# Minus the row maximum as two rows of the contraction of the attention scores, and a new order of calls

## The diff under test

The contraction of the shifted scores has 98 rows for 96. On the query side, rows 96 and 97 hold the high and low part of minus the row maximum divided by 1024; on the key side both rows hold 1024, written once by GpSimd at the start. The transposed maximum therefore has to arrive on partitions 96 and 97, laid out head by head over 1024 columns: eight transposes of two columns each for one transpose of 16 columns, and a copy of 2 x 1024 for one of 16 x 128. The selector products, twelve in each unit, are gone, and so are `selc` and its load. The calls of TensorE, ScalarE, VectorE, GpSimd and the DMA queue stand in a new order. Cut to its core:

```diff
+MAX_UNIT = 1024.0
-            qx.append(w[0:96, 0:2048].bitcast(F16).rearrange("p (h q) -> p h q", q=P))
+            qx.append(w[0:98, 0:2048].bitcast(F16).rearrange("p (h q) -> p h q", q=P))
...
-            kx.append(keys[0:96, b].bitcast(F16).rearrange("p (h q) -> p h q", q=P))
+            kx.append(keys[0:98, b].bitcast(F16).rearrange("p (h q) -> p h q", q=P))
...
-        nm2 = sb("nm2", [P, 2, 16], BF16)
-        nmr = sb("nmr", [16, 2, P], BF16)
+        nm2 = sb("nm2", [P, 2, 16], F16)
...
-        ps_m = ps_z[0:16, 0:64].bitcast(BF16)
+        ps_m = ps_z[96:98, :].bitcast(F16).rearrange("p (h q) -> p h q", q=P)
...
+        def head_rows(t, hd, rows=96):
+            return t[0:rows, 2 * hd:2 * hd + 2].rearrange("p T q -> p (T q)")
+        def half_rows(t, hd, T, rows=96):
+            return t[0:rows, 2 * hd + T]
...
# DMA queue
-                for dst, src in ((identb, c_identb), (maskc, c_mask), (selc, c_sel)):
+                for dst, src in ((identb, c_identb), (maskc, c_mask)):
...
+            load_ident()
             load_guides()
-            load_ident()
+            load_biases()
             load_x(0)
             load_x(1)
-            load_ctx(0)
-            load_taps()
             load_window()
             stage(0)
+            load_ctx(1)
+            load_ctx(0)
             load_masks()
-            load_ctx(1)
-            load_biases()
             stage(1)
             stage(2)
+            load_taps()
...
# GpSimd
+            def key_rows():
+                prep.link(pool.memset(keys[96:98, :, :].rearrange("p b w -> p (b w)").bitcast(F16), MAX_UNIT))
...
# ScalarE
             def att_rowmax(u):
+                b, q = divmod(u, QUADS)
                 act.wait_ge(d_mt, u + 1)
-                wait(act, d_st, 3 * (u - 1))
-                copy(nmr[:, u % 2], ps_m).then_inc(d_mh, 1)
+                copy(qx[b][96:98, 8 * q:8 * q + 8], ps_m).then_inc(d_mh, 1)
...
# VectorE, att_negmax
-                ts(nm2[:, u % 2, 0:8], nmax[:, u % 2], -1.0, None, ALU.mult).then_inc(d_nh, 1)
+                ts(nm2[:, u % 2, 0:8], nmax[:, u % 2], -1.0 / MAX_UNIT, None, ALU.mult).then_inc(d_nh, 1)
...
# TensorE, att_maxT
-                pe.transpose(ps_m, nm2[:, u % 2], identb[:]).then_inc(d_mt, 1)
+                for T in range(2):
+                    for g in range(4):
+                        j = 4 * T + g
+                        last = pe.transpose(ps_m[:, 2 * g + T], nm2[:, u % 2, j::8], identh[:], tile_position=(0, 96))
+                last.then_inc(d_mt, 1)
...
# TensorE, att_shifted
-                def less(dst, T, g, start):
-                    row = 4 * T + g
-                    mm(dst, selc[:, row:row + 1].to_broadcast([16, P]), nmr[:, u % 2], start=start, stop=False,
-                       skip_group_check=True)
...
-                    for g in range(2):
-                        for T in range(2):
-                            less(bank[:, g, T * P:(T + 1) * P], T, 2 * s + g, g == T == 0)
-                    mm(bank[:, :, 0:P], identb[:], m.to_broadcast([P, 2, P]), start=False, stop=False,
+                    mm(bank[:, :, 0:P], identb[:], m.to_broadcast([P, 2, P]), start=True, stop=False,
                        skip_group_check=True)
                     for g in range(2):
                         hd = 4 * q + 2 * s + g
-                        last = mm(bank[:, g], half_rows(kx[b], hd, 0), head_rows(qx[b], hd), start=False, stop=g == 1,
+                        last = mm(bank[:, g], half_rows(kx[b], hd, 0, 98), head_rows(qx[b], hd, 98), start=False, stop=g == 1,
                                   skip_group_check=True)
...
-                    for g in range(4):
-                        less(bank[:, g], 1, g, g == 0)
...
# TensorE, one stretch of its list of calls
+            heads_q(0, 0, 0)
+            heads_q(0, 0, 1)
             heads_k(1, 1, 0)
             heads_k(1, 1, 1)
-            heads_q(0, 0, 0)
-            heads_q(0, 0, 1)
+            att_scores(0, 0)
+            att_scores(0, 1)
+            proj_x1T(1, 0)
+            att_scores(0, 2)
             heads_q(0, 1, 0)
             heads_q(0, 1, 1)
-            proj_x1T(1, 0)
-            att_scores(0, 0)
+            att_scores(1, 0)
+            att_maxT(0)
             proj_x1T(1, 1)
-            att_scores(0, 1)
-            att_scores(0, 2)
-            att_scores(1, 0)
             att_scores(1, 1)
-            att_maxT(0)
+            att_scores(1, 2)
             att_shifted(0, 0)
```

More of the change, by code:

```diff
@@ L33, in decoder_layer @@
 def decoder_layer(nc, x, xn, ctxT, G, WqT, WkT, WvT, WpT, biases, w1T, cw, cb, w2T,
-                  c_ident, c_identb, c_mask, c_band, c_row, c_sel, c_bsel, c_bm, out):
+                  c_ident, c_identb, c_mask, c_band, c_row, c_bsel, c_bm, out):
     B, S, D = x.shape
@@ L245, in link @@
                 self.eng.wait_ge(self.s, self.k)
[L247 to L251, removed]
+        def head_rows(t, hd, rows=96):
+            return t[0:rows, 2 * hd:2 * hd + 2].rearrange("p T q -> p (T q)")
+        def half_rows(t, hd, T, rows=96):
+            return t[0:rows, 2 * hd + T]
         def tile_rows(t, tile, g):
-            return t[:, 16 * tile:16 * tile + 16, 64 * g:64 * g + 64].rearrange("p h (s i) -> p s h i", i=8)
+            return t[0:96, 16 * tile:16 * tile + 16, 64 * g:64 * g + 64].rearrange("p h (s i) -> p s h i", i=8)
         def slots(bank):
@@ L282, in decoder_layer @@
         PV_NORM, PV_GT = 3, 5
-        PG_LEN, PG_ONES, PG_IDENT = 4, 5, 6
+        PG_LEN, PG_ONES, PG_IDENT = 5, 6, 7
         WV_SUM, WV_SCALE = 1, 3
@@ L483, in ctx_low @@
                 last.then_inc(b_clo[b], 1)
+            key_rows()
             exponents()
@@ L487, in _ @@
             all_ones()
-            unit_half()
             lengths(0)
@@ L495, in _ @@
             rstd_traj(0)
+            unit_half()
+            split_low(2)
+            ctx_low(1)
             weights(1)
-            ctx_low(1)
-            split_low(2)
             rstd_traj(1)
@@ L608, in proj_high @@
                     act.wait_ge(b_pe[b], PART[kind] + t + 1)
+                    act.wait_ge(v_pe[b], 1)
                     copy(x1T[b][:, 0, 2 * t:2 * t + 2], ps_t[b][:, t].rearrange("p (t s) -> p t s", t=2)
@@ L745, in _ @@
             guide_parts()
+            squares(0)
             diff_high(0)
-            squares(0)
             traj_tanh(0)
+            diff_high(1)
             squares(1)
@@ L751, in _ @@
             traj_exp(0)
-            diff_high(1)
+            bias_high()
             ctx_high(0)
@@ L755, in _ @@
             weights_high(0)
+            split_high(0)
+            own_high(1)
+            window_high(0)
             ctx_high(1)
[L757 to L760, removed]
             traj_exp(1)
@@ L765, in _ @@
             split_high(3)
+            proj_high("k", 0, 0)
+            window_high(1)
+            weight_mean(0)
+            proj_high("k", 0, 1)
             traj_norm(0)
[L767 to L770, removed]
             proj_high("x", 0, 0)
@@ L773, in _ @@
             heads_even("k", 0, 0)
+            heads_even("k", 0, 1)
             weight_mean(1)
-            heads_even("k", 0, 1)
             proj_high("k", 1, 0)
+            proj_high("k", 1, 1)
             traj_norm(1)
-            proj_high("k", 1, 1)
             heads_even("k", 1, 0)
             weight_mean(2)
-            weight_mean(3)
             proj_high("q", 0, 0)
             proj_high("q", 0, 1)
+            heads_even("q", 0, 0)
             heads_even("k", 1, 1)
-            heads_even("q", 0, 0)
+            weight_mean(3)
+            proj_high("x", 1, 0)
             heads_even("q", 0, 1)
-            proj_high("x", 1, 0)
+            att_rowmax(0)
             proj_high("x", 1, 1)
-            att_rowmax(0)
             att_exp(0, 0)
@@ L797, in _ @@
             att_exp(1, 2)
+            att_high(0)
             quantise(0)
@@ L800, in _ @@
             quantise(2)
+            att_evict(1)
             att_rowmax(2)
@@ L808, in _ @@
             att_exp(2, 2)
-            quantise(3)
             att_rowmax(3)
-            att_high(0)
             heads_even("q", 1, 1)
             att_exp(3, 0)
+            quantise(3)
             att_exp(3, 1)
             att_evict(2)
-            att_high(1)
             att_exp(3, 2)
@@ L820, in _ @@
             att_rowmax(4)
+            att_high(1)
+            att_high(2)
             weight_mean(5)
-            att_high(2)
             att_high(3)
@@ L825, in _ @@
             weight_mean(7)
+            mid_norm(0, 0)
             att_exp(4, 0)
-            mid_norm(0, 0)
             att_exp(4, 1)
@@ L836, in _ @@
             att_exp(5, 1)
+            att_rowmax(6)
             att_exp(5, 2)
@@ L839, in _ @@
             x_transposed(0, 1)
-            att_rowmax(6)
+            att_evict(5)
             quantise(4)
-            att_evict(5)
-            up_centre(0, 0)
             att_exp(6, 0)
             att_exp(6, 1)
```

(156 more changed lines are left out.)

9 lines of the change are left out of this document (removed).

## The program it belongs to

```python
x = layernorm(x + trajectory_attention(x, guidance))
# cross attention, k = v = ctx
qh = (q @ Wq.T + bq).reshape(B, 16, 256, 32)      # a plain reshape: a head mixes token chunks
kh = (k @ Wk.T + bk).reshape(B, 16, 256, 32)
vh = (v @ Wv.T + bv).reshape(B, 16, 256, 32)
scores = einsum('bhqd,bhkd->bhqk', qh, kh) / sqrt(32)
scores = where(causal, -inf, scores)
attn = softmax(scores)                             # exp(s - max(s)) / sum
out = einsum('bhqk,bhkd->bhqd', attn, vh).reshape(B, 256, 512) @ Wp.T + bp
x = layernorm(x + out)
x = layernorm(x + ffn(x))      # quantised 512 -> 2048, 3-tap convolution, SiLU, quantised 2048 -> 512
```

## Where the time went without the edit

| | us |
|---|---|
| median of 3 runs | 236.74 (235.94 to 237.32) |
| profiled execution | 235.1 |
| its span, slowest of 8 cores | 233.3 |
| TensorE (PE) busy | 188.0 (81%) |
| VectorE (DVE) busy | 154.3 (66%) |
| ScalarE (ACT) busy | 151.4 (65%) |
| GpSimd (POOL) busy | 55.6 (24%) |
| chain that ended last | PE 65%, DVE 22%, ACT 5%, DMA 3% |

### Its profile

The page is one execution under the profiler, slowest core; times in us unless marked ns, Lnnn a source line. Parts: engine busy times, 40 slices in busy tenths (PEclk is TensorE's granted clock), DMA queues, the critical chain, the costliest instruction groups (busy, mean ns, idle before and its releaser), DMA issues.

```text
span 233.3 us, 3873 instructions; the slowest of 8 cores (227.6 to 233.3 us)
## 1 busy us (share of the span) xinstructions
PE 188.0 (81%) x1490; PEld 120.5 (52%) x1490; DVE 154.3 (66%) x300; ACT 151.4 (65%) x215; POOL 55.6 (24%) x85
## 2 busy tenths in 40 slices
PE   0358479999999989999999799999865995197470
PEld 0245344576475755647655487765653894033230
DVE  0666858246513565675567863778799999997952
ACT  3444969573865632798997758887688458570552
POOL 0221585991810000000223000104400003401432
PEclk9999679999999985999999959999997999559996
DMA  5999945315050000059600000000000000000022
GB/s 140 301 261 272 276 162 181 117 63 180 4 174 8 0 0 3 0 195 313 217 0 4 0 3 0 4 0 3 0 0 0 3 1 0 0 3 0 0 90 90
DMA packets 9026, 17.89 MB, mean 77 GB/s; under 512 B 1064, under 2 KB 2600, under 8 KB 8496
## 3 DMA queue, kind: packets, MB, share of 16 engines
q1 hardware_dynamic: 9008, 17.65, 23.8%
HBM read 16.60 MB, written 1.05 MB: 76 GB/s over the span
## 4 chain that ended last, share of the span: by engine, by line
PE 65%; DVE 22%; ACT 5%; DMA 3%; issue 2%; SPq 1%; POOL 0%; DVEq 0%; POOLq 0%
DVE work L1131 7%; PE ps_o L1578 5%; PE ps_y L1436 5%; PE ps_f L1640 5%; PE ps_y L1535 4%; PE ps_f L1659 4%; DMA work<-in_xn 3%; DVE parts L1140 3%; DVE parts L1157 3%; PE ps_f L1608 2%; PE ps_f L1457 2%; PE ps_o L1418 2%; PE ps_x L1608 2%; PE ps_z L1418 2%; PE ps_f L1366 2%; PE ps_x L1366 2%
## 5 line engine op out<-in xcount | busy, mean ns | idle before, releaser
L440 POOL TENSOR_TENSOR parts<-oT,parts 128x256 f16<-128x256 f32 x8 | 6.2, 784 | 83.4 <-ACT parts L524 83.4
L1068 DVE TENSOR_REDUCE nmax<-ps_x 128x2 f32<-128x512 f32 (+1 forms) x24 | 15.9, 685 | 9.9 <-PE ps_x L1511 5.1
L448 POOL TENSOR_TENSOR work<-work,on 128x1024 f32<-128x1024 f32 x3 | 8.1, 2698 | 42.3 <-ACT on L524 42.3
L1131 DVE SCALAR_TENSOR_TENSOR work<-ps_f,taps,work 128x255 f32<-128x255 f32 x32 | 13.7, 476 | 6.6 <-ACT work L698 6.2
L394 POOL TENSOR_TENSOR sm<-sm,halves 128x1 f32<-128x1 f32 (+1 forms) x14 | 10.6, 756 | 31.2 <-DVE sm L946 21.5
L1640 PE MATMUL ps_f<-ctxb,w 128*128 128x256 f16 x128 | 15.2, 273 | 2.9 <-DVE work L1131 2.9
L534 ACT ACTIVATE junk8a<-rawb 128x2048 int8<-128x2048 f32 x8 | 15.2, 1900 | 2.7 <-DMA rawb<-in_w1T 2.7
L1659 PE MATMUL ps_f<-w,work 128*128 128x512 fp8e4 x32 | 10.1, 486 | 7.9 <-ACT work L524 7.9
L540 ACT ACTIVATE q8a<-rawb,wsc 128x2048 int8<-128x2048 f32 x8 | 15.7, 1991 | 0.0
L1640 PEld LDWEIGHTS ps_f<-ctxb,w 128*128 128x128 fp8e4 x128 | 12.1, 98 | 5.4 <-DVE work L1131 3.4
L1140 DVE TENSOR_REDUCE parts<-work 128x256 f32<-128x3072 f32 (+1 forms) x4 | 14.5, 3674 | 0.0
(11 more groups left out here) (267 smaller groups left out, 491.4 us busy)
## 6 DMA issues: line engine op xcount, KB each, us to landing
rawb<-in_w1T SPq DMA_DIRECT2D x4, 1024.0 KB, 5.4
rawb<-in_w2T SPq DMA_DIRECT2D x4, 1024.0 KB, 6.5
xin<-in_x SPq DMA_DIRECT2D x2, 512.0 KB, 7.5
work<-in_xn SPq DMA_DIRECT2D x2, 512.0 KB, 8.8
ctxb<-in_ctxT SPq DMA_DIRECT2D x2, 512.0 KB, 9.9
rawb<-in_WkT SPq DMA_DIRECT2D x1, 1024.0 KB, 12.7
rawb<-in_WvT SPq DMA_DIRECT2D x1, 1024.0 KB, 9.4
rawb<-in_WqT SPq DMA_DIRECT2D x1, 1024.0 KB, 12.9
```

The costliest lines, as they stand in the source:

```text
L1068: dve.tensor_reduce(dst, ps_x[:, (3 * u + s) % 2].rearrange("p (g k) -> p g k", g=heads), AX.X, ALU.max).then_inc(d_mx, 1)
L1131: last = stt(dst, src, taps[:, ht, tap:tap + 1], dst, ALU.mult, ALU.add)
```

## Timing with the edit

Faster: a run takes 2.7% less time than it did.

| | before | after |
|---|---|---|
| median, us | 236.34 (4 runs, 234.8 to 237.32) | 229.85 (4 runs, 229.45 to 230.21) |
| span of the slowest core, us | 233.3 | 227.6 |
| span of the fastest core, us | 227.6 | 225.0 |
| mean span of the 8 cores, us | 231.0 | 226.4 |
| PE / DVE / ACT / POOL busy, us | 188.0 / 154.3 / 151.4 / 55.6 | 177.7 / 153.7 / 157.4 / 65.2 |

The ratio is 0.9731, 95% interval 0.9674 to 0.9788: the change makes the kernel faster by 6.5 us, where 2.5 were forecast. The first thing to see is that in the profiled executions the slowest core gains 5.7 us and the fastest 2.6, although all run the same instructions.

A forecast was written before the change was run, and what follows sets the result against it. The prediction took TensorE to bound the attention, with ScalarE close behind. Products of 7.9 us less transposes of about 3.3 gave about 4.8 us net; about half, some 2.5 us, should remain: 234.2 us, range 229.5 to 239.0.

The forecast's parts named there:

- TensorE bounds the attention: In the attention of the two sequences TensorE was taken as the bound, busy 10.00 and 9.94 of 10.00 us.
- The net saving of TensorE, 4.8 us of products less transposes: In the attention, 96 removed selector products (7.9 us) less 56 added transposes (about 3.3 us) save TensorE about 4.8 us.
- The transposes' price: On TensorE in the attention, 0.058 us for each of 56 added transposes, about 3.3 us in all.
- The products' 0.08 us each: On the attention's chain of waits, four selector products take 0.33 us, so removing 96 was worth 7.9 us.
- ScalarE's longer copy, 6.0 us, mostly hidden by the new order: In the attention, eight ScalarE copies of minus the maximum cost 0.75 us more each; the new order should hide most.
- The rival: In the attention, ScalarE sets the pace, 6.0 us of copies surface against 4.8 saved: about 239 us; slower had chance 0.25.
- Loads and early calls worth nothing: The moved loads and early calls were taken to change the time by nothing.
- About half of 4.8 us should remain, some 2.5: Of TensorE's net saving in the attention, about half, some 2.5 us, was to remain as gain.

## Review

### Why the prediction was right in its direction and too small

**The main cause.** The kernel gained 6.5 us, 5.7 on the slowest core of the profiled executions, and most of it is TensorE's clock, not work. The attention is here the time from the end of the first query projection to the end of the second output projection. Before, the slowest core ran two stretches of 6.8 us of it at the 1.2 GHz level (granted clock 0.52 and 0.51), which cost it 3.1 and 2.7 us; after, one stretch of 3.4 us, which costs 1.7. That is 4.1 us. Both kernels have cores that do the same work without such a stretch, and their times give the prices: the first half of the attention takes 38.9 us on five cores before and 42.0 on the three whose clock fell; the second half takes 41.4 us on three cores after and 43.1 on the other five. With the clock at 2.4 GHz throughout, the change shortens the attention from 81.6 to 79.6 us, by 2.0 us. The 2.0 and the 4.1 make 6.1; the slowest cores' spans differ by 5.7, since start and tail are 0.2 us longer each. (The 81.6 us take the second half, 42.7 us, from the kernel before with a few calls moved, as before no core escaped the second fall. By the other prices of a fall of 6.8 us, 2.9 and 3.1 us, it would be 42.5 or 42.3, the work's share 1.8 or 1.6 us and the clock's 4.3 or 4.5.)

**TensorE bounds the attention.** Right. With the 96 selector products left out and nothing in their place, the attention fell from 81.6 to 75.0 us, 6.6 of the 7.9 us of products, and the whole kernel took 222.9 us.

**The net saving of TensorE, 4.8 us of products less transposes.** Mis-sized. The sum had 7.9 - 3.3 = 4.6 at its own prices and 4.8 was written; the runs show 6.6 for the products and 3.1 for the two rows with the 56 added transposes, 3.5 net. The transposes' price of 0.058 us each, 3.3 in all, fits that. The products' 0.08 us each does not all come back, since other waits close part of it: without them TensorE is busy 17.32 of 20 us between 115 and 135 us.

**ScalarE's longer copy, 6.0 us, mostly hidden by the new order.** The size was right (1017 ns against 258, eight times). The rival, that ScalarE sets the pace and the 6.0 us surface whole against what TensorE saves, came true in part in the old order: there the copies take 4.0 us of the attention, and the new layout with every call left in its place has an attention of 82.1 us, no shorter than the 81.6 of before. In the new order they take 2.2, so 3.8 of 6.0 us are hidden. The new order shortens the attention by 2.5 us with the long copy, of which 1.8 by hiding it and 0.7 by something that comes with a short copy too. With the products and the short copy kept it lengthens it, to 83.3 us, and the kernel took 235.33 us against 235.45. At full clock, then, the layout and the order pay only together. The Trainium skill, "VectorE: DVE Perf Modes", in its section on the TRN2 errata, prices a ScalarE copy out of PSUM as a fixed part plus one cycle for each element of a partition. Its figures make an estimate of 997 ns for 1024 elements; the trace agrees with 1017 ns on two partitions and 1004 on 96.

**Loads and early calls worth nothing.** Right to within about 1 us: the first query projection ends on average at 76.1 us before and 76.8 after, and the part behind the attention takes 68.9 us on core 0 and 68.8 on core 5 after, against 70.0 and 68.6.

**The step that failed** is one that the sum did not have: it priced every term at the full clock and took the clock of the kernel before as given, though the page before showed falls and the spans of its cores ran from 227.6 to 233.3 us. "About half of 4.8 us should remain, some 2.5" is close to the 2.0 of work, but partly by luck: 3.5 us were saved and 1.5 of them lost again, where the forecast had 4.8 and 2.3, and the half itself was read from no row. The 4.1 us of clock are what put the time 4.35 us under the 234.2 forecast.

**What stays open.** Why the clock falls less is not settled. Most falls come shortly after a pause of TensorE or in one, but not each pause brings a fall: after the change, cores 5 and 6 both idle some 1.6 of 3 us ahead of the first output projection, and core 5's clock falls while core 6's does not.

```profile
113.00:116.00 3.00, 1.40 (x9) 0.99 (x10) 0.97 (x4) 2.95 (x5) 1.30 (x2) 1.00 0.19 72
116.00:120.00 4.00, 4.00 (x12) 1.27 (x9) 0.20 (x1) 4.00 (x6) 0.67 (x1) 0.57 0.00 0
```

```profile
112.00:115.00 3.00, 1.41 (x9) 1.00 (x10) 0.96 (x4) 2.95 (x5) 1.30 (x2) 1.00 0.20 78
115.00:119.00 4.00, 4.00 (x20) 1.59 (x18) 1.66 (x4) 4.00 (x6) 0.67 (x1) 1.00 0.00 0
```

Those are the busy times (PE first) and, right behind the five of them, the granted clock, of core 5, then of core 6; the first twelve matmuls of the projection take 4.38 us on the one and 2.70 on the other. Moving a few calls of the kernel before to take out its one pause of 1.47 us turned it into one of 1.97 us, and four cores of eight kept the second fall.

The first fall, the dearest at 3.1 us, needed no long pause. Core 5 of the kernel before up to its fall, then core 0 of the same kernel without the products, whose clock did not fall:

```profile
82.00:86.00 4.00, 3.36 (x29) 1.72 (x27) 3.25 (x7) 1.13 (x3) 0.00 (x0) 1.00 0.00 0
```

```profile
82.00:86.00 4.00, 3.36 (x28) 2.02 (x26) 3.47 (x7) 1.37 (x4) 0.00 (x0) 1.00 0.00 0
```

TensorE idles 0.64 us of 4 in both, in pauses of 0.27 and 0.36 us. With the products the clock fell here on three cores of eight, and on six of eight in the kernel with a few later calls moved; without the products it fell on none. So idle time alone does not decide it. In the new order no core fell in this half, with the products or without, and TensorE was busier there (3.83 of 4 us on core 5 after the change).

Over the kernels the count goes with both parts of the change, one launch of each. Before there were 11 falls in the attentions of the eight cores, 10 with the few calls moved, without the products 1; with the rows and the short copy none in either order, with the long copy 8 in the old order and 5 in the new; with the products and the short copy in the new order 7. So the products and the long copy each go with more falls, and how much of that is the pauses and how much the kind of work between them was not tried by itself. The Trainium skill, "TensorE: Matmul & The Clock Gate", in its section on a second failure mode, describes short idle times between groups of matmuls that make the clock go to and fro; this case agrees for 13 of the 16 falls before and after the change, which came within 4 us of a pause of 1.40 to 1.47 us, and less so for the other three, with pauses of 0.27 and 0.36 us.

### What to carry to other kernels

Before costing a change of a kernel that TensorE bounds, compare the cores: same work at different spans, with the granted clock beside it, gives the price of a fall directly (here 2.7 to 3.1 us for 6.8 us at the lower level), and work taken off TensorE can be worth that on top of its own time (96 products of 7.9 us in all, left out, gave 11.6 us). When work moves from a full engine to one that is nearly full, its new place in the order of calls is part of the change: here the new layout alone took the attention from 81.6 to 82.1 us, the order alone to 83.3, and both together to 79.6. A copy of two partitions cost as much here as one of 96 with rows as long (1017 and 1004 ns), so a layout that spreads few values over a long row pays on the copying engine.

### What the hardware showed that I had not expected

- A clock fall differs from core to core: the same instructions gave cores with none, one or two falls in the attention, so the slowest of eight cores pays more than the mean. In 15 runs of the kernel before, the mean span of a core was 231.2 us and that of the slowest 233.6; in 4 runs after, 226.8 and 227.8.
- A kernel can be faster with no less undisturbed work: with the new rows alone the attention is 0.5 us longer at full clock than before, and the kernel still took 233.25 us against 235.45; in its profiled launch no core had two falls in the attention, and three of the eight falls were of 3.4 us.
- Selector products with 16 contraction rows were not cheaper than others: four of 128 columns took 0.33 us on the chain, four score matmuls with 96 rows and 128 columns 0.23 us.
- GpSimd's fill of two partitions by 8,192 two-byte values took 6.92 us at the start and held nothing up, since GpSimd's next operation on data then waited another 0.73 us for ScalarE:

```profile
0.72 6.92 POOL L454 MEMSET keys<- 2x8192 f16 x1 [0.29 <-POOLq L1869]
7.70 0.42 POOL L458 MEMSET halves<- 128x2 f32 x3
8.85 0.73 POOL L393 TENSOR_TENSOR gsm<-gsm,halves 128x2 f32<-128x2 f32 x1 [0.73 <-ACT work L734]
```
